# Attention's side chains in another order, the last outputs by chunks, and row sums by two products with ones

**Trace summary.** The page is one execution under the profiler, slowest core; times in us unless marked ns, Lnnn a source line. Parts: engine busy times, 40 slices in busy tenths (PEclk is TensorE's granted clock), DMA queues, the critical chain, the costliest instruction groups (busy, mean ns, idle before and its releaser), DMA issues.

```text
span 1820.7 us, 69326 instructions
## 1 busy us (share of the span) xinstructions
PE 1674.1 (92%) x29781; PEld 1165.4 (64%) x29781; DVE 1190.8 (65%) x4200; ACT 799.8 (44%) x2211; POOL 479.7 (26%) x531
## 2 busy tenths in 40 slices
PE   8789888888888888879999999999999999999998
PEld 6456555555555555547777777777777777777776
DVE  5666666677666666646666666666666666666665
ACT  4544444444444444424444444444444444444444
POOL 4444444444444444401111111111111111111111
PEclk9889999999999999989999999999999999999999
DMA  5222333333233332371011111111111111111110
GB/s 186 82 55 72 77 77 82 81 78 77 68 76 77 81 81 61 89 177 30 25 31 28 29 29 30 29 27 31 26 32 26 31 27 31 28 28 30 27 29 15
DMA packets 233227, 99.87 MB, mean 55 GB/s; under 512 B 141180, under 2 KB 213704, under 8 KB 232920
## 3 DMA queue, kind: packets, MB, share of 16 engines
q1 hardware_dynamic: 232800, 95.40, 20.8%
q10 hardware_dynamic: 120, 0.04, 0.0%
HBM read 58.38 MB, written 36.96 MB: 52 GB/s over the span
## 4 chain that ended last, share of the span: by engine, by line
PE 69%; POOL 13%; DVE 9%; issue 5%; ACT 3%; DMA 1%; SPq 0%; DVEq 0%; POOLq 0%; ACTq 0%
PE ps L761 36%; PE ps L643 18%; POOL rq L1404 8%; PE ps L512 5%; PE ps L621 3%; DVE nmx L871 2%; PE ps L584 2%; POOL xb L1386 1%; POOL msq L1400 1%; POOL ol L1410 1%; POOL rxp L1383 1%; DVE xf L809 1%; PE ps L601 1%; DVE PS L880 1%; DVE kT L837 1%
## 5 line engine op out<-in xcount | busy, mean ns | idle before, releaser
L643 PE MATMUL ps<-wih,x1T 128*32 128x192 f32 x8192 | 378.4, 327 | 1.2 <-ACT ps L1332 1.2
L761 PE MATMUL ps<-whh,hTE 128*32 128x192 f32 x8192 | 355.0, 326 | 1.1 <-DVE hTE L1060 1.1
L761 PE MATMUL ps<-whh,hTO 128*32 128x192 f32 x8192 | 355.0, 326 | 0.0
L1475 POOL TENSOR_TENSOR outG<-hG,x1g 128x128 f32<-128x128 f32 x255 | 116.7, 458 | 893.3 <-DVE hG L1053 893.3
L1345 ACT ACTIVATE v<-ps 128x128 f32<-128x128 f32 x512 | 140.2, 274 | 412.6 <-PE ps L761 412.6
L643 PEld LDWEIGHTS ps<-wih,x1T 128*32 128x32 f32 x8192 | 246.3, 110 | 89.1 <-ACT ps L1332 1.4
L761 PEld LDWEIGHTS ps<-whh,hTE 128*32 128x32 f32 x8192 | 232.7, 110 | 101.4 <-DVE hTE L1060 21.7
L761 PEld LDWEIGHTS ps<-whh,hTO 128*32 128x32 f32 x8192 | 232.7, 110 | 100.1 <-DVE hTO L1060 20.2
L1033 DVE SCALAR_TENSOR_TENSOR v<-v,ps 128x64 f32<-128x64 f32 x512 | 113.7, 222 | 247.6 <-ACT v L1345 247.6
L1404 POOL TENSOR_TENSOR rq<-msq,mh 128x16 f32<-128x16 f32 x64 | 190.4, 2976 | 5.3
L1353 ACT ACTIVATE v<-v 128x64 f32<-128x64 f32 x512 | 131.6, 257 | 132.7 <-DVE v L1038 132.7
(11 more groups left out here) (144 smaller groups left out, 2036.3 us busy)
## 6 DMA issues: line engine op xcount, KB each, us to landing
xres<-in_x_dram SPq DMA_DIRECT2D x32, 256.0 KB, 2.9
xscr<-x1s SPq DMA_DIRECT2D x32, 256.0 KB, 2.0
xblk<-x1s SPq DMA_DIRECT2D x128, 64.0 KB, 2.6
x1g<-xscr SPq DMA_DIRECT2D x128, 64.0 KB, 2.0
out_dram<-outG SPq DMA_DIRECT2D x252, 32.0 KB, 1.7
x1n<-xblk SPq DMA_DIRECT2D x124, 64.0 KB, 1.9
kscr<-kx SPq DMA_DIRECT2D x30, 256.0 KB, 2.0
kx<-kscr SPq DMA_DIRECT2D x60, 128.0 KB, 2.6
```

The lines of the kernel that those rows point to most:

```text
L643: last = pe.matmul(gb[pr % 2][q][32 * j:32 * j + 32, 64:256], x1T[:, tt % 2, r, c, :], wig[:, c, :, 128 * j + 64 * q:128 * j + 64 * q + 64 ...
L761: last = pe.matmul(gb[e][q][32 * j:32 * j + 32, 0:192], h[:, c, :], whg[:, c, :, 128 * j + 64 * q:128 * j + 64 * q + 64], start=False, sto ...
L1475: g_.tensor_tensor(outG[:, tt % 2, k, :], hG[:, t % 2, :], x1g[tt % 2][:, k // 2, :], ALU.add).then_inc(s_og, 1)
```

**Old kernel.**

| what | value |
|---|---|
| time, median of 3 | 1824.44 us (1824.43 to 1825.14) |
| profiled execution, its own time | 1822.64 us |
| its span | 1820.7 us |
| TensorE busy | 1674.1 us (92%) |
| VectorE busy | 1190.8 us (65%) |
| ScalarE busy | 799.8 us (44%) |
| GpSimd busy | 479.7 us (26%) |
| chain that ended last, TensorE's share | 69% |

**Task.**

```python
xn = rms_norm(x, g_norm) * (1.0 + scale) + shift      # scale, shift = split(cond @ W_emb + b_emb)
q, k, v = heads(xn @ W_qkv)                           # 16 heads of 32
q, k = rms_norm(q, g_q), rms_norm(k, g_k)             # over the 32 of a head
attn = softmax(q @ k.T * 32 ** -0.5)                  # 256 x 256 for each head
o = attn @ v
x = x + (o + o @ W_out)
...
for t in range(256):                                  # GRU cell, h starts as cond
    r, z = sigmoid(i_r + h_r), sigmoid(i_z + h_z)     # i = x_t @ W_ih + b_ih, h_ = h @ W_hh + b_hh
    n = tanh(i_n + r * h_n)
    h = (1.0 - z) * n + z * h
x = x + hs
```

**Modification.**

- The turn of q through TensorE (`within`) moves from w = 1 to w = 2, and stands after the fourth product of the first piece; the maxima are turned at the eighth as before.
- The block sums of squares for x (`rows`, `behind`) move from w = 0 to the w = 3 of the group before, with their scale on GpSimd. The turn of x on VectorE moves from w = 1 to w = 0.
- The affine step moves from VectorE to ScalarE, into w = 1 (w = 2 for the first batch). The copies that round k and q, and the turn of q on VectorE, stand elsewhere in w = 2.
- `row_sums` multiplies both halves of PT by ones and accumulates them in PSUM, where VectorE first added the halves into PS and one product was made per head.
- The output projection of the last batch is made in chunks of 128 of its 512 inner features, in the groups behind those that bring them.

```diff
 def within(G):
 
     b, w = G // 4, G % 4
-    return ("turn", b + 1, 0, 0) if w == 1 and b + 1 < NB else None
+    return ("turn", b + 1, 0, 0) if w == 2 and b + 1 < NB else None
+
+
+def rows(G):
+
+    b, w = G // 4, G % 4
+    return 2 if G == 0 else b + 3 if w == 3 and b >= 0 and b + 3 < NB else None
 
 
 def behind(G):
 
-    b, w = G // 4, G % 4
-    return ("sums", b + 2) if w == 0 and b + 2 < NB else None
+    return ("sums", rows(G)) if rows(G) else None
...
-    PASS[5] += [_x for _x in (("maxima", _G + 1) if _G + 1 < NP else None, behind(_G), within(_G)) if _x]
+    PASS[5] += [_x for _x in (within(_G), ("maxima", _G + 1) if _G + 1 < NP else None, behind(_G)) if _x]
...
-        PS = sb("PS", [128, 4, T])
...
-                    if k == 8 and between:
-                        between()
+                    if between:
+                        between(k)
...
             def row_sums(G):
 
-                pe.wait_ge(s_ps, 2 * G + 2)
-                for j in range(4):
-                    last = pe.matmul(pR[32 * j:32 * j + 32, :], ones, PS[:, j, :], start=True, stop=True)
+                for k in range(2):
+                    for j in range(4):
+                        last = pe.matmul(pR[32 * j:32 * j + 32, :], ones, PT[:, G % 2, k, j, :], start=(k == 0), stop=(k == 1))
                 last.then_inc(s_pv, 1)
...
-                        if (c, k) == (2, 2) and between:
-                            between()
+                        if between:
+                            between(3 * c + k)
...
+            def out_chunk(i, c):
+
+                bank = BANK["out", NB - 1, i]
+                m = slice(128 * i, 128 * i + 128)
+                if c == 0:
+                    bank_free(("out", NB - 1, i))
+                pe.wait_ge(s_ol, 4 * (NB - 1) + c + 1)
+                for k, (op, wp) in enumerate(((oh[NB % 2], wo_h), (ol[NB % 2], wo_h), (oh[NB % 2], wo_l))):
+                    last = pe.matmul(ps[:, bank, :], op[:, c, m], wp[:, c, :], start=(c == 0 and k == 0),
+                                     stop=(c == KC - 1 and k == 2), skip_group_check=True)
+                if c == KC - 1:
+                    last.then_inc(s_op, 1)
...
                 elif between:
-                    between()
+                    between(4)
+                    between(8)
 
             def group(G):
 
                 if G >= 0:
                     times_v(G)
                     row_sums(G)
-                fill(first, (lambda: turn_maxima(G + 1)) if G + 1 < NP else None)
+
+
+                def turns(k):
+                    if k == 4 and within(G):
+                        passed(within(G))
+                    if k == 8 and G + 1 < NP:
+                        turn_maxima(G + 1)
+
+                if G > 4 * (NB - 1):
+                    for i in range(2):
+                        out_chunk(i, G % 4 - 1)
+                fill(first, turns)
                 if G + 1 < NP:
                     scores(G + 1)
                 if behind(G):
                     passed(behind(G))
-                inner = within(G)
-                fill(second, inner and (lambda: passed(inner)))
+                fill(second, None)
 
             for G in range(-1, NP):
                 group(G)
             for i in range(2):
-                passed(("out", NB - 1, i))
+                out_chunk(i, KC - 1)
...
             def turn_x(m):
                 v.wait_ge(s_xs2, m - 1)
+                if m > 2:
+                    v.wait_ge(s_xa, 2 * (m - 2))
                 v.transpose(xt, xq).then_inc(s_xt, 1)
-
-            def affine(b, half):
-                r = xt.rearrange("p (r c t) -> p c r t", r=8, c=KC)
-                v.wait_ge(s_xt, b - 1)
-                if b > 2:
-                    v.wait_ge(s_xlo, 2 * b + half - 4)
-                for k in range(2):
-                    c = 2 * half + k
-                    done = v.tensor_scalar((xf, xf1)[half][:, k, :].rearrange("p (r t) -> p r t", r=8), r[:, c], Aff[:, c, b:b + 1],
-                                           Shf[:, c, b:b + 1], ALU.mult, ALU.add)
-                done.then_inc(s_xa, 1)
...
-            def add_tiles(G, h):
-
-                j = slice(2 * h, 2 * h + 2)
-                v.wait_ge(s_ex, 2 * G + h + 1)
-                if G:
-                    v.wait_ge(s_pv, G)
-                v.tensor_tensor(PS[:, j, :], PT[:, G % 2, 0, j, :], PT[:, G % 2, 1, j, :], ALU.add).then_inc(s_ps, 1)
...
-                add_tiles(G, 0)
-                add_tiles(G, 1)
                 if G + 1 < NP:
                     maxima(G + 1, 0)
                     maxima(G + 1, 1)
                     squares(n, 1, 1)
                     normalize(n, 0, 1)
                 elif w == 1 and n < NB:
+                    normalize(n, 1, 0)
                     squares(n, 0, 0)
-                    normalize(n, 1, 0)
-                elif w == 3 and b and n < NB:
-                    out_sum(b - 1, 1)
+                elif w == 2 and n < NB:
+                    turn_q(n)
+                elif w == 3 and n < NB:
+                    if b:
+                        out_sum(b - 1, 1)
+                    if rows(G):
+                        x_sums(rows(G))
                 recips(G)
                 scale(G)
                 if w == 0 and n < NB:
-                    if m < NB:
-                        x_sums(m)
+                    if G == 0:
+                        x_sums(2)
+                    squares(n, 1, 0)
                     normalize(n, 1, 1)
-                    squares(n, 1, 0)
-                    if m < NB:
-                        x_mean(m)
+                    if G == 0:
+                        x_mean(2)
+                    elif m < NB:
+                        turn_x(m)
                 elif w == 1 and n < NB:
+                    turn_k(n)
+                    if b == 0:
+                        turn_x(m)
                     normalize(n, 0, 0)
-                    turn_k(n)
-                    if m < NB:
-                        turn_x(m)
-                        affine(m, 0)
                 elif w == 2 and n < NB:
-                    if m < NB:
-                        affine(m, 1)
-                    turn_q(n)
                     if b:
                         out_sum(b - 1, 0)
                 elif w == 3 and m < NB:
+                    if rows(G):
+                        x_mean(rows(G))
                     squares(m, 0, 1)
...
+            def affine(b, half):
+                r = xt.rearrange("p (r c t) -> p c r t", r=8, c=KC)
+                s.wait_ge(s_xt, b - 1)
+                if b > 2:
+                    s.wait_ge(s_xlo, 2 * b + half - 4)
+                for k in range(2):
+                    c = 2 * half + k
+                    done = s.activation((xf, xf1)[half][:, k, :].rearrange("p (r t) -> p r t", r=8), r[:, c], ACT.Identity,
+                                        bias=Shf[:, c, b:b + 1], scale=Aff[:, c, b:b + 1])
+                done.then_inc(s_xa, 1)
...
                 keep(slots(G - 1)[1])
                 if G:
                     high(G - 1)
-                if w == 0 and m < NB:
-                    square_blocks(m)
+                if rows(G):
+                    square_blocks(rows(G))
+                if w == (1 if b else 2) and m < NB:
+                    for half in range(2):
+                        affine(m, half)
+                        x_high(m, half)
                 if w == 2 and n < NB:
+                    round_k(n)
                     keep_turned_q(n, 0)
-                    scale_q(n)
-                    round_q(n)
-                    if m < NB:
-                        x_high(m, 0)
                 if G + 1 < NP:
                     keep_maxima(G + 1)
                 keep(slots(G)[0])
                 if w == 2 and n < NB:
-                    round_k(n)
-                    if m < NB:
-                        x_high(m, 1)
+                    scale_q(n)
+                    round_q(n)
                 if G + 1 < NP:
                     exps(G + 1, 0)
                     exps(G + 1, 1)
...
                     rsqrt(n, 1, 1)
                     rsqrt(n, 1, 0)
-                    if m < NB:
-                        scale_blocks(m)
+                    if G == 0:
+                        scale_blocks(2)
                 elif w == 1 and n < NB:
                     rsqrt(n, 0, 0)
                 elif w == 2 and m < NB:
                     x_low(m, 1)
                 elif w == 3 and m < NB:
                     rsqrt(m, 0, 1)
+                    if rows(G):
+                        scale_blocks(rows(G))
```

More of the change, by code:

```diff
@@ L235, in cond_resid_kernel @@
             sem(n) for n in ("projected", "squared", "reduced", "rsqrt", "normed", "turned", "v_kept"))
-        s_S1, s_mx, s_nT, s_S, s_ex, s_ps, s_pv, s_rt, s_ri, s_rb, s_o, s_oh, s_ol, s_op = (
-            sem(n) for n in ("rounded_scores", "maxima", "maxima_turned", "scores", "exps", "p_sums", "pv", "sums_turned", "recips",
```

(2 more changed lines are left out.)

**Forecast.** TensorE's waits and slow clock in attention were taken as the bound: 8.5 - 1.8 - 0.5 = 6.2 us for about 13.5 batches, 84 us, plus 2 from the last outputs; 1824 - 86 = 1738 us, range 1722 to 1770.

**Outcome.** The kernel now needs 6.7% less time.

The kernel after takes 1702.43 us (median of 4 runs, 1700.12 to 1704.13), the one before 1824.68 us (4 runs). The ratio is 0.9329 with a 95% interval of 0.9313 to 0.9345: 122 us, 6.7%, faster. The forecast was 1738 us with a range of 1722 to 1770, so the direction held and the size did not. The profiled execution has a span of 1701.2 us.

What follows compares the result with a forecast made beforehand.

Steps and rivals of the forecast that it cites:

- I take 8.5 us per batch as removed: Attention, batches of four groups: TensorE's waits and the slow clock behind them, 8.5 us taken as removed per batch.
- three (44.6, 30.1 and 19.2 us: TensorE's waits between 100 and 740 us: for kept maxima 44.6, normalized q 30.1, VectorE's partial sums 19.2 us.
- Slow clock: TensorE at the 1.2 GHz level after the longest wait in attention: an estimated 1.7 us lost per batch.
- some 9: Attention: the waits and slow clock together, some 9 us of a 48.3 us batch that can go.
- A new wait of 0.5 us a batch: Batch start: GpSimd's longer queue holds VectorE's turn of x into the next group, costing 0.5 us a batch.
- 13.5 equal batches: Attention: a net gain of 6.2 us for each of about 13.5 batches, 84 us.
- Row sums at 0.45 us a group: TensorE in attention: twice the products for the sums add about 0.45 us per group, 1.8 per batch.
- The last outputs by chunks: Last batch: about 4 us off the serial end, 1 or 2 given back in its groups, 2 us gained.
- The move of affine to ScalarE: Attention: affine goes to ScalarE, which has room, so it leaves the queue before the maxima; no size of its own.

**Why the prediction fell short by a third.**

The change made the kernel 122 us faster (1824.7 to 1702.4) because TensorE no longer waits for the other engines anywhere in the body of attention. The kernel before waited 101 us between 100 and 740 us of its span and worked part of the rest at the 1.2 GHz level. The kernel after is busy for all 540 us between 100 and 640 us, at a granted clock of 1.00. I forecast 86 us for the same reason, so the mechanism was right and its size was not. What removed the waits is the order of the calls in ScalarE's and VectorE's programs, as the runs below show.

**The step that failed: "I take 8.5 us per batch as removed".** It was 10.4. A batch of four groups (w = 0 to 3) took 48.6 us before and 39.9 after, 8.7 less, while the new row sums added 1.8. What the 10.4 are made of, by the trace:

- Waits, 7.7 us a batch. The forecast named three (44.6, 30.1 and 19.2 us in 13.2 batches, 7.1 each) and left out a fourth, 7.2 us for the block sums of x, because it was small.
- Slow clock, about 2.4 us a batch, forecast as 1.7. The granted clock was 0.95 over the stretch from 100 to 740 us, and 0.05 of 48.6 us is 2.4. I had looked at one stretch of 3.6 us at 0.53 behind one wait, which makes 0.90 over its whole group w = 2. That was the common case: eight of 13 batches granted 0.89 or 0.90 in that group. The other five granted 0.74 to 0.81, about twice the loss, and lift the mean.
- The remaining 0.3 is within what these readings can tell.

The group w = 2 of the kernel before in two batches, first the one looked at, then one of the five (start:end, length, busy and instructions, granted clock, DMA share, GB/s):

```profile
413.61:430.44 16.83, 11.21 (x79) 0.90 0.40 79
462.20:480.30 18.10, 12.48 (x83) 0.81 0.38 73
```

From its parts the forecast had 8.8 us, said "some 9" and then took 8.5, without a row that justified the discount.

**A new wait of 0.5 us a batch was forecast and did not come.** The chain was seen rightly: GpSimd's queue (reciprocal roots behind the block scale) holds up a normalization of k, and VectorE's turn of x behind it runs into the next group. The trace of the kernel after has it:

```profile
303.04 0.69 DVE L846 TENSOR_TENSOR kx<-kx,rq 128x512 f32<-128x512 f32 x1 [1.70 <-POOL rq L1429]
303.65 1.24 DVE L830 STREAM_TRANSPOSE xt<-xb 128x1024 f32<-128x1024 f32 x1
304.81 2.32 DVE L890 TENSOR_REDUCE nmx<-ps 128x4 f32<-128x1024 f32 x2
```

The maxima start at 304.81 and end at 307.13, and TensorE turns them at 307.74, where they stand in its own program. They could have started some 0.8 us earlier (in the kernel before they start 0.56 us behind TensorE's first scores, here 1.32). That delay fell into slack that I had not subtracted; 0.6 us of it was left. With VectorE's additions put back behind the same turn there was a wait, 2.1 us a batch and for the additions, which TensorE wants sooner in its group than the maxima; the kernel was 16 us slower at 1718.7.

These two steps make up (1.9 + 0.5) x 13.5 = 32 us; the measured time is 36 us under the forecast. The rest is in the ends. The forecast took 13.5 equal batches. Thirteen gained 8.7 each, and the first and the last but one together 10 more: 123 us from the first batch's first scores to the last batch's (720.8 us before, 597.6 after), where 13.5 times 8.7 is 117. Behind that the forecast had 2 us of gain, and these two traces have 3 us of loss (1056.5 and 1059.6 us; a second trace of the kernel after has 1056.9).

**Row sums at 0.45 us a group** were sized right: the lightest groups went from 9.32 to 9.76 us when they alone were changed. That run, the kernel before with only the new sums, took 1814.0 us. So the sums are not the source of the gain, and not a pure cost in the old order either. They spared VectorE 1.3 us in front of the maxima in the group that waited most, and TensorE's wait for the partial sums went.

**The last outputs by chunks, forecast at 2 us,** are not settled. Made whole again the kernel took 1704.4 us, against 1702.4 and 1701.5 in two measurements of the kernel after: the direction and size of the forecast, but with overlapping ranges. By the traces the chunks take 3.1 to 4.5 us off the serial end (4 were forecast) and cost 2.6 to 3.9 us in the last batch's groups (1 or 2 were forecast).

**The move of affine to ScalarE,** which the forecast listed among the causes, is not one. With affine back on VectorE, in its old places behind the other work of w = 1 and w = 2, the kernel took 1701.2 us.

**What carried the gain** is the order in which calls stand in ScalarE's and VectorE's programs. The longest wait of the kernel before shows it. In w = 2 VectorE turned q only behind its other work (at 421.19 us in the batch shown), and ScalarE scaled and rounded q and rounded a part of x before it copied the maxima that TensorE was waiting for (start, length, engine, line, operation):

```profile
421.93 0.72 ACT L1180 ACTIVATE qT<-kx,gqs 128x512 f32<-128x512 f32 x1 [6.73 <-DVE kx L843]
422.68 1.04 ACT L1207 CAST qTr<-qT 128x1024 fp32r<-128x1024 f32 x1
423.63 0.61 ACT L1122 CAST xh<-xf 128x512 fp32r<-128x512 f32 x1
424.15 0.36 ACT L1211 CAST nmT<-ps 128x256 fp32r<-128x256 f32 x1
424.57 0.69 PE L579 MATMUL ps<-nmT,SEL 32*128 32x512 f32 x4 [3.92 <-ACT nmT L1211]
```

Putting one thing or several back into the kernel after (in all rows but the second and third affine is back on VectorE too, which alone costs nothing; "the queue of w = 2" is VectorE's turn of q behind the scale of o, and ScalarE's work on q ahead of the copy of the maxima):

| put back | time, us | over after |
|---|---|---|
| the queue of w = 2 on VectorE and ScalarE | 1751.7 | 49 |
| ScalarE's part of that queue alone | 1711.0 | 9 |
| the turn of q in w = 1 | 1711.9 | 9 |
| that and the block sums and turn of x in w = 0 and 1 | 1722.8 | 20 |
| the block sums and turn of x alone | 1701.5 | -1, within noise |
| the queue of w = 2 and the turn of q | 1779.4 | 77 |
| all three | 1783.6 (1777.7 to 1789.1) | 81 |

The last row leaves 30 us to the kernel before with the new sums (1814.0). In that kernel VectorE waits 2.3 us for GpSimd's root at a normalization of q, and in the kernel before itself 4.2 us, with two ready turns behind it, which then delay what the next group needs of VectorE. Moving that one call behind the turns in the kernel before, and nothing else, gave 1797.6 us, 26 under the kernel before on its chip (1823.6). That the 30 us are this is an inference: the run was made in the kernel with the old sums, and two further exchanges in VectorE's queue (of squares and normalizations of k and q, in w = 0 and w = 1) were in no run by themselves.

The Trainium skill, PSUM — Partial Sum Buffer, section Engine vs sequencer instructions, says that the queues of ScalarE, VectorE and GpSimd are strictly first in, first out. By that rule a ready instruction behind a waiting one does not start, and the trace of the kernel before agrees: the normalization started at 411.28 us behind its wait of 4.24 us, and the two turns at 411.89 and 413.06 us. With the normalization moved behind them the turn of x was done before the root came.

The parts do not add up: 49 and 9 us alone are 77 together. I read this as slack, of which one late queue uses up what the next would need. In the run with both, the wait in w = 2 grew from 2.4 to 2.9 us, and the granted clock fell in twelve of 13 batches instead of eight. So the losses are partly clock: with the queue of w = 2 put back, the same wait of 2.4 us cost 2.4 us in a batch where the granted clock stayed at 1.00 and 4.0 us in one where it was 0.88.

**What to carry to other kernels.**

When one engine has all the work, compute the length of a group from its bare instructions at full clock and compare that with the measured length. Here the four groups without waits, with the old row sums, came to 38.2 us in the fastest kernel against 48.6 measured before, which is the 10.4 us a batch that the forecast missed. This gives the whole prize at once, while a sum over named waits leaves out the small ones and the clock behind them. Then read the other engines' programs as queues: short steps that the busy engine waits for go ahead of long ones that nobody needs yet, and whatever must wait for a slow engine goes behind all work that is ready. Work moved onto the busy engine to relieve a queue (here products with ones) is worth undoing once the queue is in order: with the additions back on VectorE and placed ahead of its waits the kernel took 1681.9 us, 20 under the one studied.

**What the runs showed of the hardware that was not expected.**

- TensorE's clock fell to the 1.2 GHz level behind waits of 2.4 us in some batches and not in others of the same kernel with the same wait (2.38 and 2.37 us; granted 1.00 over one group, 0.88 over the other; 1.6 us between them). The length of the wait does not decide it in these traces. With all three orders put back, the wait in w = 2 was 2.9 us in every batch, and the group granted 1.00 in seven of 13 and 0.88 in six. In the kernel before with one call moved, a group with 3.3 us of standing still granted 1.00 (12.7 us long), while others of the same kernel granted 0.77 to 0.88. With waits of 0.6 us in w = 2 all 13 batches took 10.94 us at 1.00, and with waits of 1.5 us the granted clock stayed at 1.00 from 100 to 640 us.
- A product with ones is as dear as one with V: eight more instructions of it added 0.44 us to every group, 0.055 us each, and the sixteen that multiply by V take 0.88 us. A full product of 128 x 128 x 512 in the same trace starts 0.23 us behind the last. So eight small instructions cost about as much as two of these.
- A VectorE instruction took almost three times as long while GpSimd worked beside it. In the kernel after, one normalization of k (128x512, L846) starts in each batch while GpSimd multiplies the blocks of x (128x1024, 1.90 us from 296.70), and took 1.99 us (from 297.15) in each of the six batches looked at, where the batch's other normalization of k takes 0.69 us. Over the kernel VectorE's normalizations of k went from 20.6 to 38.0 us. No wait of TensorE came of it here.
